# First group of a cross-attention and mixture-of-experts kernel: another order at the start, the fifth head in fp32, filler products on TensorE

**Profiler page.** How to read it: one execution, slowest core, us unless ns; L and a number is a source line. 1 busy time by engine, 2 the same in 40 slices (tenths; PEclk the granted TensorE clock), 3 DMA queues, 4 the chain that set the end, 5 groups by cost and what they waited for, 6 DMA issues and landing times.

```text
span 616.2 us, 13661 instructions
## 1 busy us (share of the span) xinstructions
PE 586.8 (95%) x4387; PEld 550.3 (89%) x4387; DVE 486.3 (79%) x1279; ACT 291.5 (47%) x521; POOL 389.9 (63%) x502
## 2 busy tenths in 40 slices
PE   3969999999999999999999999899999999999993
PEld 3759998999999999989999898899999999999992
DVE  6998787679779779599699879989887888887730
ACT  2525334434434435345262334566655666656731
POOL 6998898878888888789771282178344433334342
PEclk9988999999999999999999999999999999999997
DMA  6475215136325336142240146788878888788443
GB/s 192 181 250 169 74 70 167 49 86 179 82 80 153 81 94 170 43 132 64 82 115 2 51 160 229 236 245 223 233 222 216 228 233 244 234 230 247 128 55 47
DMA packets 60489, 92.01 MB, mean 149 GB/s; under 512 B 4260, under 2 KB 36004, under 8 KB 60440
## 3 DMA queue, kind: packets, MB, share of 16 engines
q1 hardware_dynamic: 53168, 74.53, 39.3%
q0 software_dynamic: 7168, 16.78, 13.1%
q10 hardware_dynamic: 104, 0.08, 0.0%
HBM read 74.29 MB, written 17.08 MB: 148 GB/s over the span
## 4 chain that ended last, share of the span: by engine, by line
PE 79%; DVE 10%; issue 3%; POOL 3%; ACT 2%; DMA 1%; DVEq 1%; POOLq 0%; SPq 0%; ACTq 0%
PE gu L678 18%; PE gu L830 14%; PE yb L558 11%; PE mb L847 10%; PE gu L716 7%; PE yb L830 7%; PE yb L608 4%; PE mb L530 4%; PE yb L530 2%; DVE prod L1494 2%; DVE oT L1512 1%; POOL kv L1233 1%; DVE prod L1496 1%; DVE ew L1786 1%; PE yb L801 1%
## 5 line engine op out<-in xcount | busy, mean ns | idle before, releaser
L678 PE MATMUL gu<-xT,sw 128*128 128x256 f32 (+2 forms) x1104 | 136.3, 281 | 0.0
L678 PEld LDWEIGHTS gu<-xT,sw 128*128 128x128 f32 (+2 forms) x1104 | 131.8, 180 | 0.4 <-issue 0.2
L1233 POOL TENSOR_TENSOR kv<-kT 128x256 f32 (+3 forms) x232 | 106.8, 499 | 0.0
L1250 POOL TENSOR_TENSOR kvl<-kv,kvh 128x1440 fp32r<-128x1440 f32 (+1 forms) x28 | 87.7, 3131 | 25.7 <-ACT kvh L957 25.5
L1494 DVE TENSOR_TENSOR prod<-yb,qT 128x64 f32<-128x64 f32 (+10 forms) x272 | 74.5, 284 | 18.8 <-PE yb L608 13.5
L957 ACT ACTIVATE kvh<-kv 128x1440 fp32r<-128x1440 f32 (+1 forms) x28 | 37.5, 1339 | 76.1 <-POOL kv L1240 36.9
L1512 DVE TENSOR_REDUCE oT<-prod 128x256 f32<-128x2048 f32 x32 | 72.9, 2277 | 0.1
L558 PE MATMUL yb<-kvh,tlast 128*128 128x288 f32 x280 | 66.1, 297 | 0.0
L1496 DVE TENSOR_TENSOR prod<-yb,qT 128x96 f32<-128x96 f32 (+10 forms) x238 | 63.9, 268 | 0.0
L847 PE MATMUL mb<-ed,midh 128*128 128x512 f32 x180 | 57.4, 400 | 0.0
L1786 DVE TENSOR_TENSOR ew<-raw_w,ew 128x704 fp32r<-128x704 f32 x64 | 55.1, 881 | 0.3 <-ACT ew L1105 0.3
(11 more groups left out here) (219 smaller groups left out, 1322.3 us busy)
## 6 DMA issues: line engine op xcount, KB each, us to landing
raw_w<-in_L_ffn_w_gate_dram SPq DMA_DIRECT2D x16, 704.0 KB, 7.8
raw_w<-in_L_ffn_w_up_dram SPq DMA_DIRECT2D x16, 704.0 KB, 9.2
raw_d<-in_L_ffn_w_down_dram SPq DMA_DIRECT2D x16, 512.0 KB, 4.3
tlast<-toeplitz_taps SPq DMA_DIRECT2D x20, 384.0 KB, 3.6
tstep<-tap_steps SPq DMA_DIRECT2D x20, 256.0 KB, 4.1
c_t<-in_ctx_dram SPq DMA_DIRECT2D x16, 256.0 KB, 4.8
x_t<-in_x_dram SPq DMA_DIRECT2D x16, 256.0 KB, 5.0
toep<-toeplitz_taps SPq DMA_DIRECT2D x8, 512.0 KB, 3.8
```

Source lines behind the costliest of these rows:

```text
L678: last = pe.matmul(bank[0:m, u * GT:(u + 1) * GT], sw[:, c, a, col:col + m], xT[:, c, b, :], start=(c == 0 and (a, b) == PASSES[0]), stop= ...
L1233: last = pool.tensor_tensor(to[:, :, POFF[d]:POFF[d] + w], src[:, :, 0:w], src[:, :, d * B:HD * B], ALU.mult)
L1250: pool.tensor_tensor(kvl[:, s, 0:nb, :], kv[:, s, 0:nb, :], kvh[:, s, 0:nb, :].bitcast(fp32), ALU.subtract)\
```

**Old kernel.**

- time, median of 3 runs: 617.8 us (617.42 to 619.48)
- the profiled execution: its own time, span: 618.2 us, 616.2 us
- TensorE busy: 586.8 us (95%)
- VectorE busy: 486.3 us (79%)
- GpSimd busy: 389.9 us (63%)
- ScalarE busy: 291.5 us (47%)
- chain that ended last: PE 79%, VectorE 10%, issue 3%, GpSimd 3%

**Reference program.**

```python
# long convolution: k = v = ctx, q = layernorm(x)
kv = einsum('bhil,bhjl->bijhl', k_, v_)                 # products of channel pairs
y = irfft(rfft(kv, n=2 * L) * rfft(ssm_kernel, n=2 * L))[..., :L]
out = einsum('bijhl,bhil->bjhl', y + kv * D, q_)
x = x + out                                             # residual
# feed-forward on h = layernorm(x): 16 experts, 4 per token, 256 places each, and a shared one
y = sum over chosen experts of weight * (silu(h @ w_gate) * (h @ w_up)) @ w_down
x = x + y + silu(h @ sw_gate) * (h @ sw_up) @ sw_down
```

**Modification.**

- GpSimd makes the index arrays (`iota`) first, and VectorE makes the index masks from them ahead of the taps instead of behind the first head's pair products; the taps no longer wait for `skip`, which has a semaphore of its own.
- The loads of x of the second group are issued between the taps of heads 0 and 1, without waiting for the statistics of the first; these statistics are split, and the second tile's stands between the two halves of the first head's multiply.
- The first head's pair products wait for one tile of turned ctx (`k_ev` 1) instead of two; GpSimd inverts the deviation of x two pieces earlier.
- The queries of the first group are turned ahead of block 1 of the first head's convolution (before: ahead of block 2). In the fifth head, `mixed_out` is split: tile 0 ahead of block 2, tile 1 ahead of block 3.
- The fifth head joins the heads in plain fp32 (`WHOLE = GH + 1`), without rounding and rest.
- TensorE runs 5 products of the identity before and 17 behind the first turn of ctx, and ScalarE a copy ahead of the taps' store; their results are not used.

```diff
+    WHOLE = GH + 1
...
-    first_dram = nc.dram_tensor("first_taps", [GH, TW], fp32).ap()
+    first_dram = nc.dram_tensor("first_taps", [WHOLE, TW], fp32).ap()
...
         def whole(n):
-            return isinstance(n, int) and n < GH
+            return isinstance(n, int) and n < WHOLE
...
             load_first(0)
+            load_group(1, parts="x")
             load_first(1)
             sp.wait_ge(taps_hl, 1)
             sp.dma_start(toep_dram, padhl[:].bitcast(fp32)).then_inc(taps_out, 16)
-            sp.wait_ge(x_stat, 1)
-            load_group(1, parts="x")
             sp.wait_ge(c_tr, TT)
             load_group(1, parts="c")
...
-            sp.wait_ge(conv, 3)
-            sp.wait_ge(taps_out, 16)
-            load_toep(4, 0)
+            sp.wait_ge(conv, 1)
+            load_first(GH)
...
+                turns = between if isinstance(between, dict) else {LB // 2: between} if between else {}
...
                     if lb == LB // 2:
                         if by_halves(n):
                             last.then_inc(conv_half, 1)
-                        if between:
-                            between()
+                    if lb in turns:
+                        turns[lb]()
+                    if lb == LB // 2:
                         free(n, 1)
...
-                    convolve(GH * g, 0, lambda: mixed_out(g - 1, g))
+                    convolve(GH * g, 0, {LB // 2: lambda: mixed_out(g - 1, g, [0]),
+                                         LB - 1: lambda: mixed_out(g - 1, g, [1])})
...
-            pe.wait_ge(consts, 2)
+            def idle_products(count):
+                for _ in range(count):
+                    pe.matmul(gu[:, 1, 0:P], ident[:], ident[:], start=True, stop=True)
+
+            pe.wait_ge(consts, N_IDENT)
+            idle_products(5)
             prep_ctx(0)
-            convolve(0, 0, lambda: prep_q(0))
+            idle_products(17)
+            convolve(0, 0, {1: lambda: prep_q(0)})
...
-            act.dma_start(skip_t[:], skip.rearrange("(h a) -> h a", a=1)).then_inc(taps_in, 16)
+            act.dma_start(skip_t[:], skip.rearrange("(h a) -> h a", a=1)).then_inc(skip_in, 16)
+            act.wait_ge(consts, N_HALF)
+            act.activation(ready[:], half_neg[:, 0:1], ACT.Copy)
             act.wait_ge(pad_whole, 1)
-            act.dma_start(first_dram, pad[0:GH, :]).then_inc(first_out, 16)
+            act.dma_start(first_dram, pad[0:WHOLE, :]).then_inc(first_out, 16)
...
-            round_kv(GH, 0)
...
-            pool.wait_ge(k_ev, TT)
-            for d in range(3, HD):
+            pool.wait_ge(k_ev, 1)
+            for d in range(FIRST_POOL, HD):
+                if d == HD - 2:
+                    inverse_x(0)
                 w = (HD - d) * B
...
-            inverse_x(0)
             pairs(1, 0, 1)
...
-            low_kv(GH, 0)
...
-            dve.wait_ge(taps_in, 32)
-            dve.wait_ge(pad_ok, 1)
...
-            prep_stats(0)
-
-            dve.wait_ge(k_ev, TT)
-            for d in range(3):
...
-            dve.wait_ge(consts, N_CONST)
+            dve.wait_ge(consts, N_INDEX)
             dve.tensor_scalar(row_i[:, 1:2], row_i[:, 0:1], B - 1, None, ALU.bitwise_and)
...
             link(dve.tensor_tensor(own_b[:], before_in_b[:], same_b[:], ALU.subtract))
+
+            dve.wait_ge(taps_in, 16)
+            dve.wait_ge(pad_ok, 1)
+            link(dve.tensor_copy(pad[:, 0:L], tap_rows[:, ::-1]))
+            dve.wait_ge(skip_in, 16)
...
+            prep_stats(0)
+
+            dve.wait_ge(k_ev, 1)
+            for d in range(FIRST_POOL):
...
             dve.wait_ge(first_out, 16)
-            prep_stats(1)
-            head(0, 0, 0)
+            prep_stats(1, [0])
+            multiply(0, 0, 0, lambda: prep_stats(1, [1]))
+            add_up(0, 0, 0)
             head(1, 0, 1)
```

More of the change, by code:

```diff
@@ L115, in xattn_moe_kernel @@
         warm = place("warm", [P, 1], fp32)
+        ready = place("ready", [P, 1], fp32)
         half_neg = place("half_neg", [P, TT], fp32)
@@ L257, in xattn_moe_kernel @@
         taps_in, taps_out = sem("taps_in"), sem("taps_out")
+        skip_in, x_more = sem("skip_in"), sem("x_more")
         pad_whole, first_out = sem("pad_whole"), sem("first_out")
-        first_in = [sem(f"first_in{n}") for n in range(GH)]
+        first_in = [sem(f"first_in{n}") for n in range(WHOLE)]
         gate_in = sem("gate_in")
@@ L310, in xattn_moe_kernel @@
         N_CONST = 8
+        N_INDEX, N_IDENT, N_HALF = 3, 5, 6
         SW_PIECES = LB + SJ // 2
@@ L326, in whole @@
         def whole(n):
-            return isinstance(n, int) and n < GH
+            return isinstance(n, int) and n < WHOLE
         def whole_kv(n):
-            if n < 2:
-                return kv[:, n, 0:LB, :]
+            if n < 2 or n == GH:
+                return kv[:, n % 2, 0:LB, :]
             return kv_more[n - 2][:]
@@ L337, in xattn_moe_kernel @@
         BY_HALVES = (0, 1, 2, GH, GH + 1)
+        FIRST_POOL = 3
         def gu_bank(g, i):
@@ L372, in load_group @@
                     if "x" in parts:
+                        landed = x_more if isinstance(g, int) and g == 1 else x_in
                         sp.dma_start(x_t[:, bass.ds(g % 3, 1), t, :].rearrange("p s l -> p (s l)"),
-                                     x_g[g, t]).then_inc(x_in, 16)
+                                     x_g[g, t]).then_inc(landed, 16)
             def load_toep(n, k):
@@ L392, in load_first @@
                 src = bass.AP(h.tensor, h.offset, [[1, P], [1, L]])
-                sp.dma_start(toep[n % 2][:, n // 2, :].bitcast(fp32), src).then_inc(first_in[n], 16)
+                sp.dma_start(toep[n % 2][:, n // 2 % 2, :].bitcast(fp32), src).then_inc(first_in[n], 16)
             def load_shared(piece):
@@ L458, in _ @@
             sp.wait_ge(conv, 4)
+            sp.wait_ge(taps_out, 16)
             load_toep(5, 1)
@@ L578, in convolve @@
                 else:
-                    pe.wait_ge(kv_h, n + 1 - GH)
-                    pe.wait_ge(kv_l, n + 1 - GH)
+                    pe.wait_ge(kv_h, n + 1 - WHOLE)
+                    pe.wait_ge(kv_l, n + 1 - WHOLE)
                     if plain(n):
-                        pe.wait_ge(toep_in[s], 16 * ((n - GH - s) // 2 + 1))
+                        pe.wait_ge(toep_in[s], 16 * ((n - GH - s) // 2 + s))
                     else:
-                        pe.wait_ge(toep_in[s], 16 * n - (16 * s + 8 * PLAIN + 8 * GH - 32))
+                        pe.wait_ge(toep_in[s], 16 * n - (8 * PLAIN + 8 * GH - 16))
                 free(n, 0)
+                turns = between if isinstance(between, dict) else {LB // 2: between} if between else {}
                 if not plain(n):
@@ L600, in convolve @@
                             d = (LB - 1 - lb + m) * P
-                            last = pe.matmul(bank[:, at, 0:PW], toep[s][:, n // 2, d:d + P].bitcast(fp32),
+                            last = pe.matmul(bank[:, at, 0:PW], toep[s][:, n // 2 % 2, d:d + P].bitcast(fp32),
                                              whole_kv(n)[:, m, :], start=(m == 0), stop=(m == lb))
@@ L1193, in const @@
                 pool.wait_ge(consts, made[0])
+            const(pool.iota(row_i[:, 0:1], [[0, 1]], base=0, channel_multiplier=1))
+            const(pool.iota(col_i[:], [[1, P]], base=0, channel_multiplier=0))
+            const(pool.iota(colmod_i[:], [[0, TR], [1, B]], base=0, channel_multiplier=0))
+            assert made[0] == N_INDEX
             pool.memset(pad[:], 0.0).then_inc(pad_ok, 1)
@@ L1198, in _ @@
                                      pattern=[[-1, P]], channel_multiplier=1))
+            assert made[0] == N_IDENT
             const(pool.memset(half_neg[:], -0.5))
-            const(pool.iota(col_i[:], [[1, P]], base=0, channel_multiplier=0))
-            const(pool.iota(colmod_i[:], [[0, TR], [1, B]], base=0, channel_multiplier=0))
-            const(pool.iota(row_i[:, 0:1], [[0, 1]], base=0, channel_multiplier=1))
+            assert made[0] == N_HALF
             const(pool.iota(tok_i[:], [[0, E], [TR, NT]], base=0, channel_multiplier=0))
@@ L1225, in pairs @@
                     pool.wait_ge(conv, n - GH + 1)
+                elif isinstance(n, int) and n == GH + 2:
+                    pool.wait_ge(conv, n - 1)
                 elif not whole(n):
-                    pool.wait_ge(kv_h, n - 1 - GH)
-                    pool.wait_ge(kv_l, n - 1 - GH)
+                    pool.wait_ge(kv_h, n - 1 - WHOLE)
+                    pool.wait_ge(kv_l, n - 1 - WHOLE)
                 to = whole_kv(n) if whole(n) else kv[:, s, 0:LB, :]
@@ L1242, in low_kv @@
             def low_kv(n, s):
-                pool.wait_ge(kv_h, n + 1 - GH)
+                pool.wait_ge(kv_h, n + 1 - WHOLE)
                 if isinstance(n, int) and n == GH + 1:
@@ L1284, in first_steps @@
                 low_kv(GH + 3, 1)
-                pool.wait_ge(kv_l, GH)
+                pool.wait_ge(kv_l, 2 * GH - WHOLE)
                 low_rest(0)
```

(31 more changed lines are left out.)

**After the run.** Change in run time: -0.29%.

The changed kernel takes 616.18 us (median, 615.5 to 622.52), the kernel before 617.99 us (617.42 to 619.56) beside it: ratio 0.9971, 95% interval 0.9957 to 0.9984. It is 1.8 us faster, and 4.5 were forecast. The profiled execution took 616.53 us with a span of 614.1 us.

The account below looks back on a forecast made before the run. It took VectorE to bound the first group and TensorE the time behind it. 2.9 us from the masks plus 1.6 from TensorE made 4.5 off 617.8: 613.3 us expected, between 610.8 and 615.9.

Parts of the forecast that it names:

- VectorE bounds the first group: First group, 9 to 44 us: VectorE is the bound, 34.11 us busy of 35; TensorE carries the time behind it.
- moving the masks is worth their whole 2.9 us: First head: index masks (10.58 to 13.46 us) move to VectorE's wait for taps, so each head ends about 2.9 us earlier.
- TensorE wins another 1.2 us by turning the tokens when they are ready, and perhaps 0.4 by a warm clock: Fifth head: tokens ready at 49.64 us, turned at 50.83; claimed 1.2 us, perhaps 0.4 from the clock, 1.6 together.
- what the first group ends earlier arrives at the end almost whole: Behind the first group: TensorE, 239.28 us busy of 240 in the loop, passes the 4.5 us on almost whole.
- GpSimd keeps pace: GpSimd loses one subtraction of about 2.6 us and does not hold the others up.
- late taps would be the strongest way to the slower side: Second head's taps and ctx some 5 us late, TensorE without slack: about 620 us; slower was given 0.03.

**Why the time fell by 1.8 us and not by 4.5.**

The main cause: of the 4.5 us only 1.95 were there when TensorE began the gate products of the shared feed-forward, and these reached the end nearly whole: 2.00 us at the first product of the shared down projection (87.50 to 85.50), 2.03 at the first expert product (380.65 to 378.62), 1.8 in the median. VectorE handed over the statistics of the first group's tokens 1.57 us earlier, not 2.9, because without the masks it stood waiting for x of the second group. TensorE added 0.4 us, not 1.6, because after a wait of 1.60 us it turned them at a lower clock (0.84 from 44 to 50 us), in 1.97 us instead of 1.04.

The first gate products, in the kernel before and in the changed one (the rows are cut off by the ends of their windows, 0 to 60 and 50 to 58 us):

```profile
56.11 4.11 PE L678 MATMUL gu<-xT,sw 128*80 128x256 f32 x33
```

```profile
54.16 4.11 PE L685 MATMUL gu<-xT,sw 128*80 128x256 f32 x33
```

The chain of waits of the changed kernel, 30 to 62 us, cut to its main pieces (start, us, what):

```profile
38.89 7.26 DMA yo<-in_L_ffn_sw_down_dram
...
46.17 1.15 ACT sd L936 x2
47.32 0.71 ACT xn L940
...
48.08 1.97 PE mb L535 x8
...
54.40 5.63 PE gu L685 x48
```

It starts at the load of a piece of the shared weights. ScalarE rounds that piece ahead of the tokens, and TensorE carries the chain from the turn of the tokens at 48.08 us to 67.06 us.

Behind this stands a second limit, which a larger lead of TensorE meets. The chain of waits of the second group can also run over GpSimd, and it starts when VectorE hands over the first group's statistics. From GpSimd's inverse deviation of the first group's tokens to that of the second group's, the kernel before took 46.86 us:

```profile
47.12 0.69 POOL L1211 TENSOR_TENSOR trs<-tve,half_neg 128x2 f32<-128x2 f32 x1 [1.14 <-DVE tve L1454]
...
93.98 0.68 POOL L1211 TENSOR_TENSOR trs<-tve,half_neg 128x2 f32<-128x2 f32 x1
```

The changed kernel took 46.43 us, and five further kernels with very different starts took 46.08 to 46.12: only 0.8 us of an earlier TensorE could count there, and the change used 0.43 of it. From the second inverse to the first expert product it took 286.57 to 286.69 us in eight of nine kernels, before and changed among them. So the 2.0 us at the experts are VectorE's 1.57 and 0.43 of that slack.

The chain of waits of the changed kernel, 62 to 98 us (start, us, what):

```profile
72.17 0.70 POOL xrs L1229
...
74.71 1.07 ACT kvh L971
...
75.85 2.45 POOL kvl L1270
...
78.48 0.75 POOL midl L1278
79.23 5.32 POOL kv L1253 x8
...
84.58 1.18 ACT kvh L971
...
88.46 3.57 POOL kv L1253 x8
...
93.13 1.51 ACT xn L940 x2
...
94.69 0.66 PE mb L535 x4
```

From 72 to 94 us there is no TensorE piece in it, only GpSimd's products and rests, with what ScalarE normalises and rounds in between. When ScalarE normalises the tokens ahead of rounding the weights, there is no TensorE piece in the chain between 42 and 94 us, which is why a further lead of TensorE counts for so little. The kernel before has the same pieces 2.0 us later (its series of 5.32 us starts at 81.24): this could be read before the change, in a stretch where TensorE was busy 45.55 of 46 us and GpSimd 39.76.

Point by point:

- That VectorE bounds the first group: right, though its busy time does not show it, as GpSimd was busier (34.84 us of 35, VectorE 34.11). What shows it is the chain of the kernel before, which from 8 to 43 us is VectorE's in all its longer pieces, and the larger part of the gain, which came from moving the masks. With the masks alone put back the kernel took 617.63 us, 1.45 more by the medians and 1.2 by the ratios to the kernel before on each chip.
- That moving the masks is worth their whole 2.9 us: this step failed, by 1.3 us. VectorE's statistics of the tokens came 1.57 us earlier (46.88 to 45.31). With the masks away VectorE idled 1.70 us until x of the second group had landed at 14.3 us, and the queries were ready at 14.56. The trace of before bore this out: x was issued at 9.40 and 10.00 us and took 4.3 to 5.1 us to land, and a head that ends 2.9 us earlier with half of the statistics (1.6 us) still to come would have had to start its multiply before 14 us. The time taken off an engine is its gain only down to the next wait.
- That TensorE wins another 1.2 us by turning the tokens when they are ready, and perhaps 0.4 by a warm clock: this step failed as well, as 0.43 came. The tokens were turned 2.75 us earlier, 1.18 more than VectorE's 1.57, but that the 1.2 came was luck. The tokens were 0.7 us late because ScalarE, in order, first rounded weights whose load came at 46.15 us, and TensorE began 0.66 us before the second of their two tiles was ready, which made up for it. The clock took time instead of giving it: after a wait of 1.60 us TensorE worked at a granted clock of 0.84 from 44 to 50 us, and from the turn to the gate products it took 6.08 us, not 5.28. With the tokens put first on ScalarE the clock stayed at 1.00 and the gate products started 4.0 us earlier than before the change, nearly the forecast sum, yet the kernel took 615.64 us: only 0.5 better than the changed kernel.
- That what the first group ends earlier arrives at the end almost whole, and that GpSimd keeps pace: the 1.95 us of the change did arrive, but as a rule the step failed. VectorE's gain passes whole, since it starts GpSimd's chain; a lead of TensorE counts for 0.8 us at most in this kernel. With the tokens put first TensorE waited 1.75 us at the down projection for GpSimd. The subtraction that GpSimd lost lies ahead of the first inverse, where it added to idle time (2.09 us before the inverse, 1.14 before the change). With 2.4 us of GpSimd's work left out behind that inverse, and the tokens first, the experts started another 1.02 us earlier. With GpSimd's order changed so that TensorE need not wait, the second inverse came 1.47 us later and the kernel took 619.55 us.
- The 22 products of the identity at the start had no term in the sum. Without them the changed kernel takes 623.11 us, 6.9 more, and is slower than the kernel before, so the gain of this change hangs on them. The trace locates 4.8 us of it: the first multiply 1.47 later, then 2.5 from one pair of small VectorE instructions (2.98 and 0.15 us long instead of 0.17 and 0.50), together 3.97 at the first inverse and 3.58 at the first expert product, and 1.2 behind that. The rest lies in executions of 619.7 to 624.7 us, whose scatter is not settled.
- That late taps would be the strongest way to the slower side, about 620 us: it did not happen in the change. With x of the second group loaded ahead of the first taps the kernel took 623.10 us, but at the first multiply only 2.14 us were lost; two small VectorE instructions behind it lasted 6.0 us.

What stays open: the fp32 fifth head and the split of the turned sum were not undone one by one, and the start products were not tried in the kernel before.

**What to carry to other kernels.**

Follow the chain of waits past the stretch that is changed, through the next round of the pipeline, before a gain is summed: a busy share of 99% on one engine does not say that this engine's lead is worth anything, if the next hand-over comes from another. When work is taken off an engine, look up when the data and the other engines' results for the work behind it arrive, and price only the time down to the latest of them. On an engine that works in order, put what others wait for ahead of work that waits for a load; here that let TensorE start its gate products 2.0 us earlier, of which 0.5 reached the end.

**What the runs showed of the hardware.**

- A small VectorE instruction can last as long as a stretch of GpSimd's work. A tensor_scalar of two elements a partition, 0.17 us in the changed kernel, took 2.98 us without the 22 products of the identity at the start; with x of the second group loaded ahead of the first taps it took 2.71 us and the next one 3.29. Each time GpSimd was in a series of tensor products, and the instruction ended within 0.4 us of that series' end. "SBUF — State Buffer" of the Trainium skill says under "Who interferes with whom" that VectorE in a 2-port mode contends with GpSimd for a shared pair of ports, and that the one that issues first holds the pair for the whole instruction while the other fully blocks. The long instructions fit such blocking, but no run shows that the ports are the reason; and at 19.74 us the wait lasted over several of GpSimd's instructions (13 in 5.28 us, so about 0.4 us each), which is longer than one instruction. Why the same instruction in the same series took 0.17 us in the changed kernel is not settled.
- How fast TensorE works after a wait depended on what it did before. The turn of 8 blocks at about 13 us took 1.04 us behind the 22 products of the identity and 1.91 us without them, 0.42 us for one block, where TensorE had stood 4.28 us shortly before; the granted clock read 1.00 in both, so here the durations tell what the reading does not. "TensorE: Matmul & The Clock Gate" of the Trainium skill says under "What's actually happening" that the throttled state is the default and that activity releases it; the two durations agree with that. The slower start cost 1.47 us at the first multiply; the kernel without the 22 products took 6.9 us more in all.
- At about 48 us the turn of the tokens took 1.97 us after a wait of 1.60 us in the changed kernel, with the granted clock at 0.84 from 44 to 50 us and 0.42 us for one block. With ScalarE normalising the tokens first it took 1.36 us after a wait of 1.45 us, with the clock at 1.00 and 0.27 us for one block; the rest of the 1.36 is a wait for the second tile.
